# Four graph layers on eight cores: engine orders planned with other durations, gate activations by bank, 1/std handed over first

**Profile.** One profiled execution on the slowest core, in us unless ns is written; L12 is line 12 of the kernel. 1 busy time (PEld: TensorE's weight loads), 2 busy tenths in 40 slices (PEclk: granted clock), 3 DMA queues, 4 the chain that ended last, 5 costly groups with the idle time before them and its releaser, 6 DMA issues.

```text
span 421.8 us, 9836 instructions; the slowest of 8 cores (419.2 to 421.8 us)
## 1 busy us (share of the span) xinstructions
PE 404.5 (96%) x3619; PEld 378.2 (90%) x3637; DVE 263.8 (63%) x676; ACT 272.4 (65%) x792; POOL 179.6 (43%) x425
## 2 busy tenths in 40 slices
PE   7999999999999999999999999999999999999993
PEld 6889999998889999999999899899999997888882
DVE  4676554458457565675655483948556576678864
ACT  2433544346896653664599765557687589998793
POOL 1022324345305753555544152474734333238575
PEclk9999999999999999999999999999999999999997
DMA  7840000022000000220000000000000000000002
GB/s 196 235 132 2 2 1 2 2 62 64 2 2 2 0 2 7 57 64 2 26 27 2 2 2 2 2 2 2 25 27 3 2 0 2 2 2 2 2 2 101
DMA packets 6815, 11.26 MB, mean 27 GB/s; under 512 B 880, under 2 KB 2288, under 8 KB 6768
## 3 DMA queue, kind: packets, MB, share of 16 engines
q1 hardware_dynamic: 6768, 10.63, 8.6%
HBM read 8.53 MB, written 2.10 MB: 25 GB/s over the span
## 4 chain that ended last, share of the span: by engine, by line
PE 69%; POOL 7%; DVE 7%; ACT 6%; DMA 5%; issue 3%; SPq 2%; POOLq 0%; DVEq 0%
PE gates_rz L785 9%; PE gates_rz L786 8%; PE gates_rz L787 8%; PE gates_ih L785 5%; PE gates_ih L787 4%; PE gates_ih L786 4%; PE node_bank L861 3%; PE att_bank L998 3%; DMA bias<-in_proj_b 3%; PE att_bank L1023 2%; PE node_bank L913 2%; PE att_bank L785 2%; PE att_bank L803 2%; PE att_bank L1006 2%; PE att_bank L975 2%
## 5 line engine op out<-in xcount | busy, mean ns | idle before, releaser
L706 POOL TENSOR_TENSOR dd<-h_feat,nn 128x256 f32<-128x256 f32 x48 | 35.9, 754 | 92.0 <-ACT nn L1071 91.9
L785 PE MATMUL gates_rz<-h_hi,whh_hi 128*128 128x256 f32 x192 | 57.9, 302 | 0.8 <-issue 0.8
L785 PE MATMUL gates_rz<-u_hi,wc_hi 128*128 128x256 f32 x192 | 57.0, 297 | 0.1
L1060 ACT ACTIVATE tr<-gates_rz,half_b 128x256 f32<-128x256 f32 x48 | 22.6, 470 | 49.6 <-PE gates_ih L787 49.2
L786 PE MATMUL gates_rz<-h_lo,whh_hi 128*128 128x256 f32 x192 | 53.7, 280 | 0.0
L787 PE MATMUL gates_rz<-h_hi,whh_lo 128*128 128x256 f32 x192 | 53.7, 280 | 0.0
L786 PE MATMUL gates_rz<-u_lo,wc_hi 128*128 128x256 f32 x192 | 53.6, 279 | 0.0
L787 PE MATMUL gates_rz<-u_hi,wc_lo 128*128 128x256 f32 x192 | 53.6, 279 | 0.0
L1100 ACT ACTIVATE prob<-prob,mtop 128x128 f32<-128x128 f32 x128 | 49.8, 399 | 2.0 <-DVE mtop L1309 1.6
L1309 DVE TENSOR_REDUCE mtop<-prob 128x4 f32<-128x512 f32 (+2 forms) x50 | 28.4, 571 | 27.4 <-ACT prob L1095 27.1
L1243 DVE SCALAR_TENSOR_TENSOR pre<-tr,hn 128x256 f32<-128x256 f32 x48 | 21.4, 446 | 37.9 <-ACT hn L1061 37.9
(11 more groups left out here) (243 smaller groups left out, 1305.8 us busy)
## 6 DMA issues: line engine op xcount, KB each, us to landing
h_feat<-in_xT SPq DMA_DIRECT2D x8, 256.0 KB, 6.0
x_in<-in_x SPq DMA_DIRECT2D x8, 256.0 KB, 6.8
out<-result SPq DMA_DIRECT2D x7, 256.0 KB, 2.0
adj_in<-in_adj SPq DMA_DIRECT2D x8, 128.0 KB, 6.6
y<-in_wT SPq DMA_DIRECT2D x2, 256.0 KB, 5.7
xn<-in_wih SPq DMA_DIRECT2D x2, 256.0 KB, 6.2
y<-in_whh SPq DMA_DIRECT2D x2, 256.0 KB, 7.2
below<-in_wih SPq DMA_DIRECT2D x1, 256.0 KB, 3.5
```

What stands on the lines that cost most here:

```text
L706: pool.tensor_tensor(dd[c][:], h_feat[r][:, c, :], nn[c][:], ALU.subtract).then_inc(d_ready[c], 1)
L785: pe.matmul(o, w_hi, x_hi, start=start, stop=False, skip_group_check=True)
L1060: act.activation(tr[c][:], bank3(gates_rz[c], 2)[:, 0, :], ACT.Tanh, bias=half_b[:, c:c + 1], scale=0.5)
```

**Old kernel.**

- median of 3 runs: 423.04 us
- the fastest of them: 422.77 us
- the profiled execution: 423.63 us
- its span on the slowest core: 421.8 us (419.2 to 421.8 over the cores)
- TensorE matmul (PE) busy: 404.5 us, 96%
- ScalarE (ACT) busy: 272.4 us, 65%
- VectorE (DVE) busy: 263.8 us, 63%
- GpSimd (POOL) busy: 179.6 us, 43%

**Computes.**

```python
# x (128, 128, 256) f32: 128 graphs of 128 nodes; adj (128, 128, 128)
def _gru_cell(inp, h, w_ih, w_hh, b_ih, b_hh):
    gi = inp @ w_ih.T + b_ih
    gh = h @ w_hh.T + b_hh
    ...
    r = jax.nn.sigmoid(i_r + h_r)
    z = jax.nn.sigmoid(i_z + h_z)
    n = jnp.tanh(i_n + r * h_n)
    return (1.0 - z) * n + z * h
...
    for i in range(3):                       # L0: gated graph network, three steps
        m = jnp.einsum('bnd,de->bne', h, weight[i])
        aggr = jnp.einsum('bst,bsd->btd', A, m)
        h = _gru_cell(aggr, h, w_ih, w_hh, b_ih, b_hh)
...
    h = (x @ proj_kernel + proj_bias).reshape(b, n, H, C_HEAD)     # L1: attention, 8 heads of 32
    logit = leaky_relu(lf[:, :, None, :] + ls[:, None, :, :])
    attn = softmax(where(G == 1, logit, NEG_INF), axis=2)
    out = jnp.einsum('bijh,bjhc->bihc', attn, h)
...
    # L2 and L3: attention with one head of 256; softmax over axis 1 and elu in L2, over axis 2 in L3
...
    x = _layernorm(x + L0(x, adj))
    x = _layernorm(x + L1(x, adj))
    x = _layernorm(x + L2(x, adj))
    x = _layernorm(x + L3(x, adj))
```

**Change tried.**

- The plan multiplies the durations of ACT, DVE and POOL tasks by 1.1, takes 270 ns for a hand-over where it took 190, and has other durations for some tasks; `LEAN` and `PAIR_LEAN` hold other offsets. All this only moves stages within the order of each engine, and the number and place of the filling products.
- The activations of a gate column are two stages: `gates_rz` (both tanh of the bank `gates_rz`) can run once the r and z products are done, `gates_hn` once the third is. Before, all three waited for the third product, and the order was tanh r, the copy `hn`, tanh z.
- `pre`, `nn` and `dd` lie in the buffers of `hn`, `tr` and `hn`. So tanh r of a slot waits until the slot before has written its new state.
- In the norm, GpSimd gives 1/std to its readers first, and then works out minus the mean and the shift, with a count of its own for each. The projections (`P`) wait for 1/std alone, the application of the norm for both.

The arithmetic is the same. The diff, with most context cut:

```diff
...
 ENGINES = ("sp", "pe", "act", "dve", "pool")
-LAT = 190
+MARGIN = 1.1
+LAT = 270
 WAKE = {("act", "dve"): -38, ("act", "pe"): 28, ("act", "pool"): -20, ("dve", "act"): -62, ("dve", "pe"): 66, ("dve", "pool"): -35,
...
 FILL = 0.9
+CONSTS = 4300
 SMALL_PRODUCT = 56
...
-LEAN = [[1849060, -783638, -6515738], [2535094, -2783905, -5768258], [-313736, 67244, -2168820], [-7035160, -520822, 2302105], [3816452, -6511932, -2603951], [-5834053, 2796377, -2453728], [1243313, 702122, 2404943], [-2659354, 1428812, 2228406], [-427301, -4355595, -3233944]]
-PAIR_LEAN = [-20024, 596435, -2109744, -2212246, -7189736, 2699971, -47706, -6363526]
+LEAN = [[1513265, 4656678, 173881], [16253, -13034, 2244641], [-1367378, 2152529, 2588646], [-1797917, 882177, 36488], [607023, -1428411, -2147343], [629068, -2124745, 1911906], [3590359, 1646090, -778489], [-673060, 2050164, 367366], [-669447, 1013920, 369190]]
+PAIR_LEAN = [1245610, -3436, 1408674, -2018956, -2771778, 1233468, 1088886, -1244905]
 LOADS = (["wT_0", "wih_0", "wih_1", "wih_2", "xT_0", "vectors", "whh_0", "whh_1", "whh_2", "x_0", "adj_0", "xT_1", "x_1", "adj_1", "wT_1", "wT_2", "bias1"]
...
     def task(engine, part, spent, *after):
-        T[engine, part] = (spent, [(b, lag + WAKE.get((b[0], engine), 0) if lag else lag) for b, lag in after if b])
+        T[engine, part] = (spent * (1 if engine in ("pe", "sp") else MARGIN), [(b, lag + WAKE.get((b[0], engine), 0) if lag else lag) for b, lag in after if b])
...
-    task("dve", ("consts",), 4300)
+    task("dve", ("consts",), CONSTS)
     task("dve", ("biases",), 400, loaded("vectors"), of("dve", "consts", lag=0))
-    task("dve", ("heads",), 1200, loaded("bias1"), of("dve", "biases", lag=0))
+    task("dve", ("heads",), 2700, loaded("bias1"), of("dve", "biases", lag=0))
     for gate in range(GATES):
...
             task("pe", ("panel", q), 860, *deps, *([of("dve", "centre", int(m[1]))] if m != "bias" else []), of("dve", "heads"))
-            task("dve", ("panel", q), 700, of("pe", "panel", q), of("dve", "panel", q - 1, lag=0))
+            task("dve", ("panel", q), 1000, of("pe", "panel", q), of("dve", "panel", q - 1, lag=0))
         if what != "terms":
...
                     if g:
-                        deps += [of("dve", "gates_u", g - 1, c), of("act", "gates_u", g - 1, c)]
+                        deps += [of("dve", "gates_u", g - 1, c), of("act", "gates_rz", g - 1, c)]
                         deps += [of("pe", "gates_h", g - 1, KC - 1, GATES - 1, lag=0)]
...
             last = [of("dve", "gru", g - 1, c), of("act", "gru", g - 1, c, lag=0)] if g else []
-            task("act", ("gates_u", g, c), 1074, of("pe", "gates_u", g, c, GATES - 1), of("dve", "biases"), *last)
-            task("dve", ("gates_u", g, c), 800, of("act", "gates_u", g, c, lag=LAT - 358), *last[:1])
+            task("act", ("gates_rz", g, c), 720, of("pe", "gates_u", g, c, 1), of("dve", "biases"), *last)
+            task("act", ("gates_hn", g, c), 360, of("pe", "gates_u", g, c, GATES - 1), of("act", "gates_rz", g, c, lag=0))
+            task("dve", ("gates_u", g, c), 800, of("act", "gates_hn", g, c), *last[:1])
             task("act", ("gru", g, c), 400, of("dve", "gates_u", g, c))
...
         more = POOL_APPLY * (n - 1)
-        task("pool", ("norm0", q), 1350, of("dve", "norm0", q))
+        task("pool", ("norm0", q), 1600, of("dve", "norm0", q))
         if n > 1:
...
             spent = {"T": cost(0, 218), "P": 748 if layer == 1 else 718, "R": cost(20, 56), "X": 690 if layer == 1 else cost(20, 168),
-                     "Y": 436 if layer == 1 else cost(0, 109), "O": 660, "A": 218 if layer == 1 else cost(0, 432)}[kind]
+                     "Y": 436 if layer == 1 else cost(0, 109), "O": 750, "A": 218 if layer == 1 else cost(0, 432)}[kind]
             task("pe", part, spent, *deps)
...
             elif kind == "P":
-                scaled = of("pool", "norm0", q) if layer == 1 else att("pool", A1, lag=LAT - more) if layer == 2 else att("pool", (2, "A", 0), 2, lag=LAT - more)
+                scaled = of("pool", "norm0", q, lag=LAT - 560) if layer == 1 else att("pool", A1, lag=LAT - 560 - more) if layer == 2 else att("pool", (2, "A", 0), 2, lag=LAT - 560 - more)
                 if layer == 1:
-                    task("dve", part, 450, me("pe"), scaled)
+                    task("dve", part, 540, me("pe"), scaled)
                 else:
...
                 if u == n - 1:
-                    task("pool", part, cost(844, 168) if layer == 1 else cost(848, 20), drain[b])
+                    task("pool", part, cost(950, 120) if layer == 1 else cost(950, 40), drain[b])
             elif kind == "R":
...
                 task("act", name(1), cost(0, 386), me("dve"))
-                task("dve", name(2), cost(200, 200) if layer == 2 else 80, me("act", 1))
+                task("dve", name(2), cost(200, 200) if layer == 2 else 170, me("act", 1))
             elif kind == "O":
-                task("dve", part, 400, me("pe"))
+                task("dve", part, 330, me("pe"))
             elif kind == "Y":
...
             elif layer == 1:
-                task("dve", part, 1500 if u < n - 1 else 1775, me("pe"), *([of("pool", "more0", q)] if u else [of("act", "apply0", q)]))
+                task("dve", part, 1520 if u < n - 1 else 1900 if n == 1 else 1790, me("pe"), *([of("pool", "more0", q)] if u else [of("act", "apply0", q)]))
                 drain[b] = of("dve", *part, lag=LAT - 900 if u < n - 1 else LAT - 1175)
                 if u == n - 1:
-                    task("pool", part, 1350 + more, me("dve"))
+                    task("pool", part, 1600 + more, me("dve"))
                     task("act", name(1), 493, of("pool", *part, lag=LAT - more))
...
                 task("dve", name(2), cost(520, 942), me("act"), att("pool", A1, 1))
-                task("pool", name(2), 1350 + more, me("dve", 2))
+                task("pool", name(2), 1600 + more, me("dve", 2))
                 task("act", name(3), 493, of("pool", *name(2), lag=LAT - more))
...
                 last = [of("sp", "store", old, lag=3000)] if old is not None else []
-                task("pool", part, 1350 + more, me("dve"), *last)
+                task("pool", part, 1600 + more, me("dve"), *last)
                 task("act", name(1), 493, of("pool", *part, lag=LAT - more), *last)
...
         return LEAN[arg[0]][0]
-    if what in ("agg", "gates_h", "gates_u", "gru", "split", "turn"):
+    if what in ("agg", "gates_h", "gates_u", "gates_rz", "gates_hn", "gru", "split", "turn"):
         return PAIR_LEAN[SLOTS[arg[0]][0]]
...
         u_hi, u_lo = (sb(n, [P, KC, TOK], F32R) for n in ("u_hi", "u_lo"))
-        tr, tz, hn, pre, nn, dd = ([sb(f"{n}_{c}", [P, TOK]) for c in range(KC)]
-                                   for n in ("tr", "tz", "hn", "pre", "nn", "dd"))
+        tr, tz, hn = ([sb(f"{n}_{c}", [P, TOK]) for c in range(KC)] for n in ("tr", "tz", "hn"))
+        pre, nn, dd = hn, tr, hn
...
                 pool.wait_ge(moments_ready[s][w], count)
-                pool.tensor_scalar(minus_mean[s][w][:, 0:n], mv[s][w][:, 0:n, 0], -1.0, 0.0, ALU.mult, ALU.add)
                 settle(pool.tensor_scalar(veps[s][w][:, 0:n], mv[s][w][:, 0:n, 1], 1.0, EPS, ALU.mult, ALU.add))
-                settle(pool.tensor_tensor(rstd[s][w][:, 0:n], veps[s][w][:, 0:n], minus_half[:, 0:n], ALU.pow))
+                pool.tensor_tensor(rstd[s][w][:, 0:n], veps[s][w][:, 0:n], minus_half[:, 0:n], ALU.pow).then_inc(shift_ready[s][w], 1)
+                settle(pool.tensor_scalar(minus_mean[s][w][:, 0:n], mv[s][w][:, 0:n, 0], -1.0, 0.0, ALU.mult, ALU.add))
+                pool.wait_ge(shift_ready[s][w], 2 * count - 1)
                 pool.tensor_tensor(shift[s][w][:, 0:n], minus_mean[s][w][:, 0:n], rstd[s][w][:, 0:n], ALU.mult).then_inc(shift_ready[s][w], 1)
...
                 w, count = norm(q, i)
-                pool.wait_ge(shift_ready[s][w], count)
+                pool.wait_ge(shift_ready[s][w], 2 * count)
                 if i == 0:
...
                                       u_hi[:, kc, :], u_lo[:, kc, :], start=False, stop=(kc == KC - 1))
-                if gate == GATES - 1:
+                if gate:
                     last.then_inc(gates_filled[c], 1)
...
                     act.wait_ge(bias_done, 1)
-                act.wait_ge(gates_filled[c], g + 1)
+                act.wait_ge(gates_filled[c], 2 * g + 1)
+                if g:
+
+                    act.wait_ge(h_ready[c], g)
                 act.activation(tr[c][:], bank3(gates_rz[c], 2)[:, 0, :], ACT.Tanh, bias=half_b[:, c:c + 1], scale=0.5)
+                act.activation(tz[c][:], bank3(gates_rz[c], 2)[:, 1, :], ACT.Tanh,
+                               bias=half_b[:, KC + c:KC + c + 1], scale=0.5).then_inc(z_ready[c], 1)
+
+            def gate_hn(g, c):
+                act.wait_ge(gates_filled[c], 2 * (g + 1))
                 act.activation(hn[c][:], bank3(gates_ih[c], 2)[:, 1, :], ACT.Identity,
```

(14 more changed lines are left out.)

**Outcome.** New time over old: 0.983, so faster.

| | before | after |
|---|---|---|
| median | 423.0 us | 415.95 us (415.72 to 416.77, 4 runs) |
| ratio to before | | 0.983, 95% interval 0.982 to 0.985 |
| span of the slowest core | 421.8 us | 415.0 us (412.4 to 415.0) |

Some executions of these kernels took 4% or more longer, with a lower granted clock on one or both dies (441.0 us at 0.93 for the kernel before), and the ratios leave them out.

The account below looks back on a forecast made before the run. The prediction took TensorE to bound the kernel nearly everywhere. From 423 us it took 1 us for the norm's hand-overs and 4 us for holes filled with work, giving 418 us, range 411 to 425.5 us.

Parts of the forecast that it names:

- the recurrent stretch: Recurrent part: split gate activations and earlier 1/std bring next to nothing, since TensorE idles only 1.05 and 0.60 us there.
- the closing chain of norm, apply and store: Last 12 us, with TensorE busy for only 5.09 us: one chain that stays as it is.
- The holes behind the last slot: Behind the last slot: a fifth of TensorE's 20.7 us of filling products is filled with work, 4 us.
- The norm: Ending chain: projection no longer waits for minus_mean and shift (0.27 us each), over two or three hand-overs, about 1 us.
- The way to the slower side: Behind the last slot: a third more filling products before ready work, 20.7 to 27.6 us, kernel 430 us; chance 0.04.

**Why the time was forecast rightly and two of its steps were not.**

**The main cause.** The kernel became 7 us faster (423.0 to 415.95 us) because TensorE now waits less at the start of its products, and this takes two halves of the change together: another order of stages, from another table of planned times with offsets that go with it, and gate activations that really start when that order needs them. The waits are counted as time lost between starts: for each matmul, the distance to the next start less the usual distance after such a matmul. On one core they fell from 30.0 to 16.9 us. The new plan with the old code took 421.6 us, 1.4 us less than before. The new code with the old plan took 422.9 us, nothing less. The new plan with the split activations and the old norm took 416.3 us. Each half is worth little alone; the split is worth 5.3 us, but only in the order that was planned for it. Shown is that the two belong together. Which part of the new table makes the order good is not shown, as the next paragraph tells.

**What the plan tells, and what it does not.** A plan's length is what the list scheduler works out for its own order from its own table of times. Lengths from different tables can't be compared: the order of the changed kernel is 416.6 us long with 270 ns and the factor 1.1, and 406.5 us with 190 ns and no factor. So the third column times each order by one table, the changed kernel's durations with 190 ns and no factor (worked out with the planner in the kernels; nothing of it ran on the chip). In us:

| kernel | its own plan | its order by the one table | measured | over the one table |
|---|---|---|---|---|
| before (190 ns) | 407.3 | | 423.0 | |
| before with the new offsets (190 ns) | 413.5 | | 428.5 | |
| changed code, order of before | 407.3 | 413.9 | 422.9 | 9.0 |
| changed kernel, planned with 190 ns and no factor | 419.6 | 419.6 | 431.7 | 12.1 |
| changed kernel (270 ns, factor 1.1) | 416.6 | 406.5 | 415.95 | 9.5 |

The last three rows have the same code of the stages and differ in their orders and their filling products. By the one table the new order is 7.4 us shorter than the old one, and on the chip it is 7.0 us faster. Every order runs 9 to 12 us over that table. With 270 ns and the factor 1.1 the same three orders are 450.2, 455.1 and 416.6 us long: the new order is again the shortest, but the distances are far larger than on the chip. That the changed kernel comes out at the length of its own plan is a property of its longer times, and not by itself a sign of a better order.

The run with the short times put back took 431.7 us, and TensorE lost 29.8 us between starts and not 16.9. It does not show that short planned times make TensorE wait: its order is 13.1 us longer by the one table, out of 15.7 us measured, and only the remaining 2.6 us could be waits that the plan did not see. The offsets matter as much as the times. With the longer times and the offsets of before, the planner comes to 445.3 us and not 416.6, and with the new offsets and the old table the kernel took 428.5 us. So neither the longer times nor the new offsets give the good order alone. Whether offsets chosen anew for the changed code with 190 ns and no factor would give as good an order was not run, and so it stays open whether the longer times bring anything of their own.

**Why the split matters in this plan.** In the new order of ScalarE other stages stand between the r and z activations and the copy hn in 23 of the 48 gate columns. With the r and z activations moved behind the third product, the copy was done 0.88 us after that product and not 0.53, the new state 5.70 us after it and not 5.30, and TensorE lost 22.7 us between starts and not 16.8. The last new state was transposed at 347.9 us and not at 353.3, so nearly all of the gain comes in the recurrent part. What is not settled is which single waits make up these 5.9 us: they are spread over all stretches.

**The time.** The forecast of 418 us (411 to 425.5) held, with faster by 5 us forecast and 7 us measured, and it is luck that it came so near. The sum was 4 us from holes filled with work and 1 us from the norm. Of these about 1 and 0.3 us are found, while the larger part of the gain came from the recurrent stretch, which the sum put at nothing. One step held as it was said: the closing chain of norm, apply and store stays. From the start of the last matmul to the end it is 7.1 us before and after, on the same core.

**The recurrent stretch, forecast to bring next to nothing: wrong.** The prediction read TensorE's 1.05 and 0.60 us idle in two stretches of 60 us as all that it waited. Waits shorter than the overlap of two matmuls leave no idle time. Counted by the distance of starts, the kernel before lost 19.0 us between 16 and 340 us, the changed one 11.1. The last new state was transposed 4.3 us earlier (352.8 to 348.5 us), and that is the larger part of the 6.7 us by which the span of that core fell.

**The holes behind the last slot, forecast to be filled with work for 4 us: wrong as put.** The filling products did not become fewer; they went from 275 to 344. A little work did move: 400 matmuls that are no filling products followed the last transposition of a new state before, and 376 do after, about 1.1 us by their usual distances, where 4 us were forecast. The term was also read too large: 20.7 us is the time of products whose records overlap (219 ns each), while one takes 56 ns of TensorE, so the 275 take 15.4 us. From the last transposition to the end the same core became 2.4 us shorter. The 58 more filling products behind it (266 to 324) cost 3.2 us and the moved work gives 1.1 us, so some 4.5 us of the stretch are waits that are gone.

**The norm, forecast at 1 us: over-sized.** With the old norm put back the kernel took 416.3 us, so it is worth 0.3 us, within the spread of the runs. The sum counted the two instructions of 0.27 us each, which no longer stand ahead of 1/std, on two or three norms of the ending chain. Why they bring so little is not shown. In the changed kernel TensorE shows no idle time from 360 to 400 us, with filling products over such hand-overs; with half of these products GpSimd's power (POOL rstd) is in the chain again, with about 2 us. The old norm was not tried there.

**The way to the slower side was real, only smaller.** The prediction's rival was that longer planned times bring a third more filling products in front of ready work, for +7 us. They grew by a quarter (275 to 344), and the 69 more take 3.9 us of TensorE. With half the filling (158 products where there were 344) the changed kernel took 413.4 us where it took 415.95: of 10.4 us taken out, 2.6 us stood on the path. By the same share the 69 cost about 1 us, an estimate. The changed kernel with half the filling is 9.6 us under the kernel before, but the kernel before was not run with less filling, so this is not what the change itself would gain.

**What to carry to other kernels.**

Compare two static orders by one table of times only: here the new order was 7.4 us shorter than the old one by one table and 7.0 us faster on the chip, while the plans' own lengths (407.3 and 416.6 us) pointed the other way. Keep the offsets with the table that they were chosen for: the new offsets with other times gave slower kernels (431.7 and 428.5 us), and the new times with the old offsets a longer plan (445.3 us, not run). Try an earlier release in the code together with an order that uses it: apart they were worth 0 and 1.4 us, together 7. Size filler work anew when the plan changes (half of it was 2.6 us faster here), and measure a pipelined engine by the distance of its starts, not by its busy share.

**What the runs showed of the hardware.**

TensorE's busy share hid the waits: it rose from 96% to 97% of the span while the time lost between starts fell by 13 us of 30. A matmul of 258 columns lasts 0.29 us in the trace while the next starts after 0.12 us, and a small bf16 product of 128 columns lasts 0.22 us while the next starts after 0.056 us. The first matmul of 258 columns behind the small bf16 products had 0.20 to 0.21 us to the next start. The clock did not need the dense filling: with 158 small products where there were 344, the granted clock stayed at 1.00 from 340 to 400 us, with TensorE busy for 19.17, 18.45 and 19.39 of 20 us in its three windows. It fell only after the last matmul. How few would do was not tried.
